# Transposes and router logits in one matmul, positions of the sorted tokens computed earlier, ranks on GpSimd

## The diff under test

A matmul with a tile of `cur_hi` (then `cur_lo`) as the stationary operand and the 136 columns [identity, Wg_hi, Wg_lo] as the moving one gives the token rows and the logits together ("R", two tiles of 128 tokens for each use of `spare`); it takes the place of the fp32 transposes ("P") and of the separate logit matmuls in phases 0 to 5. The logits now travel in the rows, and a row grows from 133 to 141 columns. For the sorted phases GpSimd sums the logits, compares each of the six pairs of experts once and forms the ranks; VectorE keeps the maximum, the difference and the gate. Classes are formed before the gate's weights. Counting goes from step 16 to 13, the scatters from steps 19 to 42 to steps 17 to 33, and the first scan of the moving average from step 22 to 11. Several small tiles share memory with `ema`.

```diff
-RW = 133
+LOGITS = 2 * E
+XL = P + LOGITS
+ID_COL = XL
+GATE_COL = XL + 1
+RW = XL + 1 + E
...
 SORTED = {
-    "P": (43, 45, 51, 53), "P copy": (46, 48, 53, 57), "P split": (44, 46, 49, 55),
-    "P logits": (46, 51, 54, 57), "I": (46, 52, 55, 59), "I copy": (49, 55, 59, 62),
-    "I split": (47, 56, 59, 63), "G": 49, "G copy": 52, "ema": (22, 25, 27, 30, 34, 36), "ema tanh": 36,
-    "A": 39, "A add": 41, "gates": (7, 8, 8, 10), "tanh": 13, "weights": 15, "count": 16, "ranks": 15,
-    "places": (17, 18), "pairs": (22, 22), "order": 23, "pick": 27, "jobs": 31, "table": 35,
-    "scatter": (19, 20, 20, 20, 21, 23, 24, 24, 25, 27, 31, 33, 35, 35, 40, 42), "ema 2": (2, 3, 4, 5, 6, 9),
+    "P": (43, 45, 51, 53), "P split": (44, 46, 49, 55), "R": (47, 48, 50, 51, 54, 55, 57, 58),
+    "R copy": (50, 51, 53, 54, 57, 58, 60, 61), "I": (46, 52, 56, 59), "I copy": (49, 55, 59, 62),
+    "I split": (47, 56, 59, 63), "G": 49, "G copy": 52, "ema": (11, 25, 27, 30, 34, 36), "ema tanh": 36,
+    "A": 39, "A add": 41, "gates": (8, 9, 11, 13), "tanh": 16, "weights": 16, "classes": 13, "count": 13, "ranks": 13,
+    "places": (15, 16), "pairs": (21, 22), "order": 23, "pick": 27, "jobs": 31, "table": 35,
+    "scatter": (17, 18, 18, 19, 20, 21, 22, 23, 24, 25, 26, 28, 29, 31, 32, 33), "ema 2": (2, 3, 4, 5, 6, 9),
     "ema tanh 2": 8, "A 2": 11, "A add 2": 14}
 DENSE_PHASE = {
     "N": (-4, 1, 18, 20, 9, 13, 14, 16), "N copy": (-4, 4, 21, 23, 12, 16, 16, 19),
     "N split": (-4, 6, 22, 24, 13, 17, 21, 20), "N logits": (-4, 7, 24, 25, 14, 18, 20, 21),
     "first gates": ((0, 0, 1, 1), (9, 9, 10, 10), (27, 28, 29, 29)), "first tanh": (3, 12, 31),
-    "first weights": (3, 11, 30), "G": (4, 12, 30, 38), "G copy": (6, 14, 34, 42), "P": (22, 35, 54, 64),
-    "P copy": (25, 40, 57, 67), "P split": (23, 36, 53, 68), "P logits": (26, 37, 57, 69),
-    "I": (55, 61, 59, 63), "I copy": (59, 64, 62, 66), "I split": (59, 63, 63, 67), "sorted G": 57,
-    "sorted G copy": 60, "gates": (24, 24, 26, 27), "tanh": 28, "weights": 28, "count": 28, "ranks": 27,
+    "first weights": (3, 11, 30), "G": (4, 12, 30, 38), "G copy": (6, 14, 34, 42), "P split": (23, 36, 53, 68),
+    "R": (26, 27, 37, 39, 57, 58, 69, 70), "R copy": (29, 30, 40, 42, 60, 61, 72, 73), "pick weights": 20,
+    "I": (55, 61, 59, 63), "I copy": (58, 64, 62, 66), "I split": (59, 63, 63, 67), "sorted G": 60,
+    "sorted G copy": 63, "gates": (24, 24, 26, 27), "tanh": 28, "weights": 28, "classes": 28, "count": 28, "ranks": 27,
     "places": (31, 32), "pairs": (43, 45), "order": 46, "pick": 49, "jobs": 49, "table": 52,
...
+            for _k in range(_b * TILES // PAIR_TILES, (_b + 1) * TILES // PAIR_TILES):
+                T_AT["R", _p, _k] = ph(_p, steps_of(_p)["R"][_k])
+                COPY_AT["R", _p, _k] = ph(_p, steps_of(_p)["R copy"][_k])
...
+            def pick_weights(r):
+
+                if r == 1:
+                    pool.tensor_copy(ident_wg[:, 0:P], ident[:])
+                else:
+                    pool.wait_ge(spare_full, T_TURN["R", 2 * r - 3, NT // PAIR_TILES - 1] + 1)
+                pool.tensor_copy(ident_wg[:, P:XL], wg_split[:, r].rearrange("p s e -> p (s e)").bitcast(F32)
+                                 ).then_inc(picked_wg, 1)
...
+            flat = ties[:].rearrange("p t a b -> p (t a b)")
+            gaps = flat[:, 0:NT * PAIRS_OF_E].rearrange("p (t k) -> p t k", k=PAIRS_OF_E)
+            beaten = beats[:].rearrange("p t a b -> p (t a b)")[:, 0:NT * 2 * PAIRS_OF_E].rearrange(
+                "p (t k) -> p t k", k=2 * PAIRS_OF_E)
+
+            def row_gates(n, part):
+
+                key, g, r = GATES[n][:3]
+                g0 = ROW_GATE_STEPS * (n - FIRST_ROW_GATE)
+                if part == 0:
+                    pool.wait_ge(spare_free, T_TURN["R", key[1], NT // PAIR_TILES - 1] + 1)
+                    pool.wait_ge(gate_ready, n)
+                    pool.wait_ge(class_step, CLASS_STEPS * (key[1] + 1))
+                    by_hi, by_lo = (rows[g][:, :, P + k * E:P + (k + 1) * E] for k in range(2))
+                    pool.tensor_tensor(lg[:], by_hi, bg_bc[:, r:r + 1, :].broadcast_to([P, NT, E]),
+                                       ALU.add).then_inc(row_gate_step, 1)
+                    pool.wait_ge(row_gate_step, g0 + 1)
+                    pool.tensor_tensor(lg[:], by_lo, lg[:], ALU.add).then_inc(row_gate_step, 1)
+                    pool.wait_ge(row_gate_step, g0 + LOGITS_SUMMED)
+                    for a, first in enumerate((0, 3, 5)):
+                        later = E - 1 - a
+                        pool.tensor_tensor(gaps[:, :, first:first + later], lg[:, :, a + 1:E],
+                                           lg[:, :, a:a + 1].broadcast_to([P, NT, later]),
+                                           ALU.subtract).then_inc(row_gate_step, 1)
+                if part == 1:
+                    pool.wait_ge(row_gate_step, g0 + 5)
+                    pool.tensor_scalar(beaten[:, :, 0:PAIRS_OF_E], gaps, 0.0, None, ALU.is_gt).then_inc(row_gate_step, 1)
+                    pool.tensor_scalar(beaten[:, :, PAIRS_OF_E:2 * PAIRS_OF_E], gaps, 0.0, None,
+                                       ALU.is_le).then_inc(row_gate_step, 1)
+                    pool.wait_ge(row_gate_step, g0 + 7)
+                    pool.tensor_tensor(rank[:, :, 0:2], beaten[:, :, 0:7:6], beaten[:, :, 1:4:2],
+                                       ALU.add).then_inc(row_gate_step, 1)
+                    pool.tensor_tensor(rank[:, :, 2:4], beaten[:, :, 7:9], beaten[:, :, 9:11],
+                                       ALU.add).then_inc(row_gate_step, 1)
+                    pool.wait_ge(row_gate_step, g0 + 9)
+                    pool.tensor_tensor(rank[:, :, 0:2], rank[:, :, 0:2], beaten[:, :, 2:5:2],
+                                       ALU.add).then_inc(row_gate_step, 1)
+                    pool.tensor_tensor(rank[:, :, 2:4], rank[:, :, 2:4], beaten[:, :, 5:12:6],
+                                       ALU.add).then_inc(row_gate_step, 1)
+                    pool.wait_ge(row_gate_step, g0 + 11)
+                    pool.tensor_scalar(half_sel[:], rank[:], 2.0, 0.5, ALU.is_lt, ALU.mult).then_inc(row_gate_step, 1)
...
-                    dst = rows[g][:, tiles_of(b), 0:H]
-                    src = spare[:].rearrange("p (t h) -> p t h", h=H)
+                    tiles = tiles_at(name)
+                    dst = rows[g][:, tiles[0]:tiles[-1] + 1, 0:XL]
+                    src = spare[:, 0:len(tiles) * XL].rearrange("p (t w) -> p t w", w=XL)
                 nc.scalar.copy(dst, src).then_inc(spare_free, 1)
...
+            def row_gates(n, part):
+
+                g0 = ROW_GATE_STEPS * (n - FIRST_ROW_GATE)
+                d0 = GATE_STEPS * FIRST_ROW_GATE + ROW_ARG_STEPS * (n - FIRST_ROW_GATE)
+                if part == 2:
+                    dve.wait_ge(row_gate_step, g0 + LOGITS_SUMMED)
+                    dve.tensor_reduce(top1[:], lg[:], AX_X, ALU.max).then_inc(gate_step, 1)
+                    dve.wait_ge(gate_step, d0 + 1)
+                    dve.tensor_tensor(below[:], lg[:], top1[:].unsqueeze(2).broadcast_to([P, NT, E]),
+                                      ALU.subtract).then_inc(gate_step, 1)
+                if part == 3:
+                    dve.wait_ge(row_gate_step, g0 + ROW_GATE_STEPS)
+                    dve.wait_ge(gate_step, d0 + 2)
+                    dve.tensor_tensor(below_sel[:], below[:], half_sel[:], ALU.mult).then_inc(gate_step, 1)
+                    dve.wait_ge(gate_step, d0 + 3)
+                    dve.tensor_reduce(gap[:], below_sel[:], AX_X, ALU.add).then_inc(gap_done, 1)
+                    dve.wait_ge(gap_done, n + 1)
+                    dve.tensor_tensor(gate_arg[:], below[:], gap[:].unsqueeze(2).broadcast_to([P, NT, E]),
+                                      ALU.subtract).then_inc(gate_arg_done, 1)
...
-            def classes(n):
+            def classes(p, n):
+                if p == 1:
+                    dve.wait_ge(gate_step, GATE_STEPS * n + 9)
+                else:
+                    dve.wait_ge(row_gate_step, ROW_GATE_STEPS * (p - 1))
...
+            def rows_and_logits(name):
+
+                p, k = name[1:]
+                g, r = PHASES[p]
+                pe.wait_ge(cur_ready, S_TURN["P", p, k * PAIR_TILES // TILES] + 1)
+                pe.wait_ge(picked_wg, r + 1)
+                for i, t in enumerate(tiles_at(name)):
+                    here = slice(t * P, (t + 1) * P)
+                    dst = spare[:, i * XL:(i + 1) * XL]
+                    pe.matmul(dst, cur_hi[g][:, here], ident_wg[:], start=True, stop=False)
+                    ins = pe.matmul(dst, cur_lo[g][:, here], ident_wg[:], start=False, stop=True)
+                ins.then_inc(spare_full, 1)
```

More of the change, by code:

```diff
@@ L35 @@
 TR = 4
-RW = 133
+LOGITS = 2 * E
[3 more added lines that the diff above has]
+RW = XL + 1 + E
 WIDE = RW + P
-ID_COL = 128
-GATE_COL = 129
+PAIR_TILES = 2
 LN_EPS = 1e-05
@@ L45 @@
 GATE_STEPS = 10
```

(68 more changed lines are left out.)

## What the kernel has to compute

```python
xn = _layernorm(x)                       # x: (8, 512, 128)
def _more_forward(x, Wg, bg, W1, b1, W2, b2):      # E = 4, R = 4, TOPK = 2, F = 512
    cur = x
    for r in range(R):
        flat = cur.reshape(-1, h)
        logits = flat @ Wg[r] + bg[r]
        vals, idx = jax.lax.top_k(logits, TOPK)
        w = jax.nn.softmax(vals, axis=-1)
        cw = jnp.sum(jax.nn.one_hot(idx, E) * w[..., None], axis=1)
        hmid = jax.nn.gelu(jnp.einsum('nh,ehf->enf', flat, W1) + b1[:, None, :])
        y = jnp.einsum('enf,efh->enh', hmid, W2) + b2[:, None, :]
        cur = cur + jnp.einsum('ne,enh->nh', cw, y).reshape(b, s, h)
    return cur
out = x + silu(ema(xn) + xn * omega) + _more_forward(xn, ...)
```

## The kernel as it stood

| | |
|---|---|
| median of 3 runs | 639.1 us (637.58 to 644.45) |
| profiled execution | 637.7 us, span 635.9 us |
| TensorE busy | 599.0 us (94%) |
| VectorE busy | 475.4 us (75%) |
| ScalarE busy | 507.9 us (80%) |
| GpSimd busy | 394.5 us (62%) |
| TensorE's share of the chain that ended last | 62% |
| granted TensorE clock, mean | 0.987 |

### Profiler output for the unedited kernel

One profiled execution on the slowest core, in us unless ns is written; L12 is line 12 of the kernel. 1 busy time (PEld: TensorE's weight loads), 2 busy tenths in 40 slices (PEclk: granted clock), 3 DMA queues, 4 the chain that ended last, 5 costly groups with the idle time before them and its releaser, 6 DMA issues.

```text
span 635.9 us, 11145 instructions
## 1 busy us (share of the span) xinstructions
PE 599.0 (94%) x3284; PEld 496.4 (78%) x3284; DVE 475.4 (75%) x1081; ACT 507.9 (80%) x982; POOL 394.5 (62%) x404
## 2 busy tenths in 40 slices
PE   8899999989999999999999999999899988999992
PEld 7578886878878888888888888887678867778872
DVE  6997965689967988689877997677556855667663
ACT  4889787878897879888897889787788857879872
POOL 5656477353884468645875379478746665586254
PEclk9989999999999999999999999999899998999998
DMA  8310033755967689686976797688775788899950
GB/s 226 109 38 30 2 102 117 249 207 208 358 238 250 238 315 355 193 273 256 359 249 208 267 352 270 226 293 299 255 262 207 251 314 315 256 252 322 358 198 33
DMA packets 74009, 148.01 MB, mean 233 GB/s; under 512 B 8743, under 2 KB 42718, under 8 KB 69470
## 3 DMA queue, kind: packets, MB, share of 16 engines
q1 hardware_dynamic: 66116, 135.17, 60.5%
q0 software_dynamic: 7360, 11.87, 6.7%
q10 hardware_dynamic: 474, 0.28, 0.2%
HBM read 37.42 MB, written 13.14 MB: 80 GB/s over the span
## 4 chain that ended last, share of the span: by engine, by line
PE 62%; POOL 11%; DVE 7%; issue 6%; DMA 5%; ACT 5%; another core or an unknown queue 1%; SPq 0%; POOLq 0%; ACTq 0%; DVEq 0%
PE y L1603 9%; PE z L1576 9%; PE z L1586 9%; PE y L1600 9%; PE z L1583 9%; PE y L1601 9%; POOL sorted_rows L877 5%; PE spare L1498 4%; POOL state L857 3%; DVE h_lo L1395 2%; PE misc L1520 2%; POOL out_dram L891 2%; ACT z L1040 2%; PE misc L1519 2%; ACT h_hi L1042 1%
## 5 line engine op out<-in xcount | busy, mean ns | idle before, releaser
L1395 DVE TENSOR_TENSOR h_lo<-z,h_hi 128x512 fp32r<-128x512 f32 (+1 forms) x432 | 250.8, 592 | 89.6 <-ACT h_hi L1042 65.2
L1040 ACT ACTIVATE z<-z,w_job 128x512 f32<-128x512 f32 (+1 forms) x368 | 213.3, 580 | 67.2 <-PE z L1586 51.9
L1042 ACT CAST h_hi<-z 128x512 fp32r<-128x512 f32 (+1 forms) x432 | 221.8, 513 | 13.7
L857 POOL TENSOR_TENSOR state<-state,weighted 128x512 f32<-128x512 f32 (+1 forms) x90 | 108.8, 1209 | 90.6 <-DVE weighted L1320 89.6
L1603 PE MATMUL y<-h_lo,w_job 128*128 128x512 f32 (+1 forms) x368 | 132.4, 360 | 8.4 <-DVE h_lo L1395 4.3
L1576 PE MATMUL z<-cur_hi,w_job 128*128 128x512 f32 (+2 forms) x368 | 137.3, 373 | 0.8 <-DMA w_job<-w_all 0.6
L1600 PE MATMUL y<-h_hi,w_job 128*128 128x512 f32 (+1 forms) x368 | 130.2, 354 | 5.1 <-ACT h_hi L1042 3.4
L1583 PE MATMUL z<-cur_hi,w_job 128*128 128x512 f32 (+2 forms) x368 | 128.9, 350 | 0.0
L1601 PE MATMUL y<-h_hi,w_job 128*128 128x512 f32 (+1 forms) x368 | 128.9, 350 | 0.0
L1586 PE MATMUL z<-cur_lo,w_job 128*128 128x512 f32 (+2 forms) x368 | 128.8, 350 | 0.0
L877 POOL DMA_INDIRECT sorted_rows<-rows,position_i x96 | 100.9, 1051 | 31.7 <-issue 18.8
(11 more groups left out here) (177 smaller groups left out, 785.1 us busy)
## 6 DMA issues: line engine op xcount, KB each, us to landing
w_job<-w_all SPq DMA_DIRECT2D x35, 1026.5 KB
w_job<-w_all SPq DMA_DIRECT2D x57, 514.5 KB
w_job<-w_all SPq DMA_DIRECT2D x57, 512.0 KB
gate_bc<-gate_rows SPq DMA_DIRECT2D x71, 256.0 KB
rows<-sorted_rows SPq DMA_DIRECT2D x24, 266.0 KB, 4.4
gate_bc<-gate_rows SPq DMA_DIRECT2D x37, 128.0 KB
sorted_rows<-rows,position_i POOLq DMA_INDIRECT x96
rows<-wide_rows SPq DMA_DIRECT2D x4, 266.0 KB, 4.5
```

The lines of the kernel that those rows point to most:

```text
L857: pool.tensor_tensor(state[job.g][:, cols_at], before, weighted[:, j % TR, 0:job.n], ALU.add).then_inc(added, 1)
L1040: nc.scalar.activation(zs, zs, ACT.Gelu_apprx_tanh, bias=bias).then_inc(gelu_done, 1)
L1042: nc.scalar.copy(h_hi[:, s % ZR, 0:job.n], zs).then_inc(hi_act, 1)
L1395: dve.tensor_tensor(h_lo[:, s % ZR, 0:job.n], zs, hs.bitcast(F32), ALU.subtract).then_inc(lo_done, 1)
```

## Timing with the edit

Slower: a run takes 5.2% more time than it did.

| | before | after |
|---|---|---|
| median (lowest to highest) of 10 runs | 641.42 us (634.18 to 644.45) | 673.98 us (668.78 to 680.14) |
| ratio, 95% interval | | 1.0517 [1.0472, 1.0563] |
| profiled execution, span | 637.7 us, 635.9 us | 684.83 us, 683.1 us |
| TensorE busy; idle in the span | 599.0 us; 36.9 us | 615.7 us; 67.4 us |
| granted TensorE clock, mean | 0.987 | 0.949 |

The kernel is slower by 5.2%. The profiled execution of after is 1.6% above the median of its kernel, so its spans are a little large.

What follows compares the result with a forecast made beforehand. TensorE, busy 69.04 of 70 us in a sorted phase, was taken as the bound: 32.2 us removed less 22.1 added gains 10.1, so 639.1 - 10.1 + 1.5 (small waits) = 630.5 us, range 623 to 645.

Steps and rivals of the forecast that it cites:

- worth little, because TensorE has almost no idle time there: Side work of the sorted phases: scattering rows sooner and an earlier scan were both claimed to gain little; no size given.
- GpSimd's room for 12 more operations: Off TensorE's path: GpSimd, busy 44.03 of 70 us, has room for some 12 small added operations a phase.
- The term for small waits: PSUM copies needed within a step and GpSimd's longer chain feeding the counting: about 1.5 us of new waits.
- The price of the merge: TensorE, phases 0 to 5, 24 blocks: 32.2 us removed, 192 merged matmuls at 0.115 us add 22.1 us.
- The rival that 136 columns cost what 512 do: Merged matmuls at 0.23 us each add 44.2 us, ending at 651 us; slower by over 1% had chance 0.17.
- all in stretches where it is the limit: TensorE in phases 0 to 5: the net gain of 10.1 us was claimed to fall wholly where TensorE bounds.

## Looking back

### Why the prediction was wrong

It said 630.5 us; the kernel took 673.98 against 641.42, a ratio of 1.0517 [1.0472, 1.0563].

**The main cause: the earlier steps, that is an early scan, early positions and dense scatters, stall the middle of the sorted phases.** While GpSimd issues its train of row scatters, one every 1.27 us with only an addition here and there, the gelus of jobs 6 to 8 (of 13, 0 to 12) wait 1.4 to 3 us for matmuls that are recorded as long started, TensorE runs dry behind them, and its clock falls to half for part of what follows. In phase 3 these three jobs went from 11.6 to 21.6 us; the other ten together became 1.3 us shorter. That the steps are the cause is shown by putting them back: with the merge kept but scan, positions and scatters at their old steps the kernel took 645.98 us against 647.3 (0.9969 [0.9931, 1.0007]); adding only the early positions to that made it 1.0294 of before, adding only the early scan 1.0227. Dense scatters alone in the kernel before made 1.0288.

**Why these small moves matter.** In phases 1 to 4 of the kernel before VectorE's scan happened to run as the third scatter started, and stretched it from 0.96 us to 1.7. In the 24 phases of all traces with such a pause jobs 6 and 7 took 8.7 to 10.1 us together, in the 42 without 12.3 to 19.7 (phases of one kernel repeat the same steps, so these are fewer trials than they seem). The early scan is over before the train; early positions put the train ahead of the scan. Either is enough to lose the pause, and putting back one of the moves in after gives back only part: 1.1 points for the scatters, 3.1 for the scan. With the scan put back alone the pause is there again and jobs 6 and 7 of phase 3 take 4.20 and 4.58 us, but under the dense scatters the stall then comes in job 8, with 11.75 us. So it is shown that a stall of jobs 6 and 7 goes with a train without a pause; that the pause is what prevents it is argued, as no kernel put one in by itself. In the stalls the signals of three steps came 0.08 us apart, while the up matmuls of one such step take 0.35 us, so the signals seem to be held up and not the matmuls. What holds them up stays open.

**The clock made it dearer.** TensorE's busy time grew from 599.0 to 615.7 us although its work fell. Its granted clock was 1.00 for the 7.2 us of job 6 in which it idled for 2.1, and 0.67 in the 10.3 us behind, a mixture of the two levels 2.4 and 1.2 GHz. Idle time grew by 30.5 us and busy time by 16.7, which is the 47.2 us between the two profiled spans (the medians lie 32.6 us apart).

**The step that failed** is the sentence that early positions, scatters and scan are "worth little, because TensorE has almost no idle time there". A row with TensorE busy for 69.04 of 70 us shows that nothing is to be gained by earlier work. It doesn't show that nothing can be lost: ScalarE was busy for 59.69 and GpSimd for 44.03, and TensorE's queue lives on a gelu that comes back in time. The prediction looked at GpSimd's room for 12 more operations, and not at what ran beside its scatters. It also read one stretch for all. Phase 6 of the kernel before, with no scan beside its scatters, has the stall already; TensorE is busy for 68.90 of 74.20 us there:

```profile
485.36:559.56 74.20, 68.90 (x370) 56.41 (x369) 46.90 (x109) 57.58 (x112) 45.02 (x43) 0.98 0.79 273
```

**The term for small waits was too small as well.** It was 1.5 us. The counting of the classes, three steps earlier, waits for ranks whose chain on GpSimd and VectorE is longer, and the early scan (2.32 us on VectorE at 224.44) stands in that chain just ahead of it: 6.6 us in 5 waits, up to 1.8 each, where before had 0.5. With the scan back at its old step 2.5 of the 6.6 us remained, and job 3 of phase 3 fell from 5.96 to 4.77 us. A wait for `cur_lo` from GpSimd, 2.5 us, is new as well.

**The price of the merge was right, and its worth was not.** Predicted was 1.34 us a block before and 0.92 after; measured was 1.34 and 0.90. Matmuls with weights of their own start 0.11 us apart at 8 columns and at 136 alike. The Trainium skill, TensorE: Matmul & The Clock Gate, section LDWEIGHTS (loading the stationary operand), gives about P / 1.2 ns for loading P columns of weights, 107 ns here as an estimate by that page; four such matmuls in 0.40 us, 0.10 us each, come near it. The rival that 136 columns cost what 512 do is out. But with old steps the 12 us taken from TensorE's busy time (602.5 to 590.5, both with half the weight loads) left the time where it was, 638.91 against 638.49 us. With old steps and full loads (645.98 us) TensorE met other waits instead. Those for the counts and for `cur_lo`, which now hang on the longer chain on GpSimd, grew from 0.5 to 4.3 us; those for sorted rows to be read back from DRAM from 1.1 to 3.3; and that of the stall, ahead of the down matmuls, from 2.2 to 8.1, nearly all in phases 5 to 7. Phases 0 to 4 became 4.4 us shorter and phases 5 to 7 10.2 us longer; with half the weight loads 7.8 shorter and 3.6 longer. So the sentence that the net gain lies "all in stretches where it is the limit" failed too. These are readings of one execution each, and no run took one of these waits away alone.

**The bytes of the weight loads were ruled out.** With W1 left out of the loads of the jobs of 256 tokens, 18.4 of 148.9 MB, after still took 1.0515 [1.0457, 1.0574] of before. The number of packets was the same, and was not tested.

### What to carry to other kernels

Price a merge of matmuls by the distance of weight loads, but price the moves in its step tables by themselves: put them back first, keep the merge, and add one at a time. An engine that is 99% busy has little to win from earlier side work and can lose much: here by a train of indirect DMAs on GpSimd and by a long VectorE instruction ahead of a short chain. Read more than one phase before you call it typical. When an old schedule has operations of VectorE in the midst of such a train, look in the trace whether one of them makes a pause before you move it.

### What the runs showed of the hardware

- An indirect scatter of 128 rows takes GpSimd 0.96 us, and the next starts 0.30 us later. If a scan on VectorE (fp32, both inputs in SBUF, 512 columns, 1.21 us) is already running as it starts, it takes 1.58 to 1.93 us; if the scan starts 0.19 us after it, 0.98. The scan is stretched as well, to 2.32 us, when additions and subtractions of GpSimd run beside it. The Trainium skill, GPSIMD Engine Reference, section 1. Specifications, says that GpSimd shares its SBUF interfaces with VectorE and contends with VectorE instructions that have two SBUF inputs; both numbers agree with that.
- During a stall of jobs 6 to 8 the semaphore updates of three up steps came at 333.96, 334.04 and 334.11 us, while the three matmuls of one such step take 0.35 us. The gelu of an earlier step started 8.2 us behind the record of its last matmul.
- Matmuls of 8 and of 136 moving columns with weights of their own both start 0.11 us apart, and a 512-column one behind four of them takes 0.28 us to the next start in place of 0.23.
- After 2.1 us of idle time in a stretch of 7.2, the granted clock was 0.67 over the next 10.3 us, though TensorE was busy for 7.55 of them.
